# Weight transposes of the experts moved to the fourth batch and behind its projection

## The chip, the cores and the metric

The kernel runs on one core of a Trainium2 chip. The metric is the device time of one execution, in microseconds (us). Engines: PE is TensorE, DVE is VectorE, ACT is ScalarE, POOL is GpSimd, SP is SyncE, which here only issues DMAs.

## The reference

An attention block on x (4 batches of 1024 tokens, 128 wide) and a mixture of 8 experts (hidden width 512, each token goes to its 2 best experts), each with a layer norm ahead of it and one behind it, added to x:

```python
q = einsum('bsd,ed->bse', x, Wq) + bq          # k and v alike
qn, kn = _layer_norm(q), _layer_norm(k)
attn = sigmoid(einsum('bse,bte->bst', qn, kn) / sqrt(D) - log(S))
out = (einsum('bst,bte->bse', attn, v) @ Wo.T + bo) * layerscale
...
logits = einsum('bsh,eh->bse', x, gate_w) + expert_bias    # softmax, top_k of 2
h = gelu(einsum('bsh,ih->bsi', x, w_up[e]), approximate=False)
y = einsum('bsi,hi->bsh', h, w_down[e])
out = out + sparse_w[..., e:e + 1] * y
```

## The kernel before

The program has two stages. The **attention stage** goes over 32 score tiles, J = 0 to 31: batch b = J // 8, block j = J % 8 of 128 keys against all 1024 queries. A tile is six matmuls into `psS` (`scores`), a sigmoid on ACT (`probs`) and, one tile later, two matmuls that add probs times v to `psO` (`pv`). In a batch's last tile ACT copies `psO` to `oT`, and in the next batch, or behind tile 31 for the last, PE projects it (`pj`, three steps).

Between these, PE does **steps**: small groups of matmuls whose results go to one of two banks of `psW`, in turn, and are read from there by ACT, DVE or both. Kinds are `xT` (transposes of x), `qkv` (eight a batch, read by DVE), `kT`, `qT`, `pj` (read by DVE), `rt` (counts for the routing, read by DVE), and the subject here: `wu` (four transposes of one expert's up weights) and `wd` (four matmuls of its down weights with a centring matrix), both read by ACT into `wup` and `wdn`. A step waits until the step before the last, which had the same bank, has been read. There are 8 `wu` and 8 `wd`, one pair for each expert. All engines go through one list, `plan`, written in advance, and each takes its own part of it in order.

Expert weights come from HBM into `stage_up` and `stage_dn`, two buffers each. SP loads experts 0 and 1 at the start; `load_expert(e)` for e from 2 waits until step `wd` of expert e - 2 is done. Behind these loads, in the same queue of SP, stand the first four copies of `wup` into `w_tile` (`copy_weights`, which waits for the ACT copy of the last `wd`), and behind them the loads of sorted tokens (`load`, `xin`).

The **expert stage** takes tokens sorted by expert, in two halves of 39 tiles of 128 tokens (batches 0 and 1, batches 2 and 3). The order comes from the routing, which DVE works out for the first half in batches 2 and 3 (`CHOOSE` at tile 20, `rt` and `SLOTS` at tiles 24 and 25). Then POOL scatters the first half's rows to `sorted_x` with 32 indirect DMAs, one after the other, and SP loads them back tile by tile once all have landed. PE turns a tile (`turn_x`), does `up` and `down`, ACT the gelu, DVE the copy to `yo`, POOL the scatter of the results. A last part mixes and normalises.

A batch's steps: tile 0 has `qkv` 0 to 2 of the next batch behind its `pv`, tile 1 `qkv` 3 to 5, tile 2 `qkv` 6 and 7, tiles 3 and 4 `kT` and `qT`, tile 7 `xT`; the `pj` steps of the batch before stand in tiles 1 and 2, or 2 and 3 in the last batch. `weights_of` puts one weight step in each of the tiles 0, 1, 5 and 6, before the `pv`: experts 0 and 1 in batch 0, 2 and 3 in batch 1, and so on. In batch 2, `norm_n` of batch 1 stands on ACT in tile 5 and waits for statistics that DVE makes.

## Time and profile before

| what | value |
|---|---|
| median of 3 runs | 405.44 us (405.23 to 406.71) |
| the profiled execution, its own time | 407.63 us |
| its span, first to last instruction | 405.8 us |
| PE busy | 323.2 us, 80% |
| DVE busy | 219.1 us, 54% |
| ACT busy | 173.2 us, 43% |
| POOL busy | 145.3 us, 36% |
| mean granted TensorE clock | 0.928 of full speed |

The profiled execution takes 1.8 us more than its span, and is 2.2 us above the median. Busy shares are means over stages; what ends a stage is read from the waits of that stage and from the chain of work that ended last. A PE row counts every matmul of 32-bit data as two, so a step of four matmuls stands as x8, save the transposes of weights, which stand as x4.

### The profile page before, as it was taken

The numbers are of one execution on the slowest core, as the hardware profiler recorded it, in microseconds if no ns is written. First come the engines' busy times: TensorE is split into PE (matmuls) and PEld (weight loads), VectorE is DVE, ScalarE is ACT, GpSimd is POOL, SyncE is SP. The second block draws the span as 40 slices with busy tenths as digits, with TensorE's granted clock in tenths as the row PEclk, the third lists the DMA queues.
The fourth block names the chain that finished last, engine by engine and source line by source line (L and its number), as shares of the span: only waits on it lengthen the run. The fifth ranks groups of instructions, "written<-read, shape, count | busy, mean of one in ns | idle before, by whom it ended". The sixth has DMA issues, their size and how long they took to land.

```text
span 405.8 us, 7182 instructions
## 1 busy us (share of the span) xinstructions
PE 323.2 (80%) x1993; PEld 257.5 (63%) x1993; DVE 219.1 (54%) x1035; ACT 173.2 (43%) x398; POOL 145.3 (36%) x175
## 2 busy tenths in 40 slices
PE   4848999989998999996058999999999989992000
PEld 3425566556754666763058999999999979991000
DVE  3377664468956986883938511111211157672893
ACT  2365264416652556546034633344333433332540
POOL 3000000000000000677702777777777774553030
PEclk9996999999999999999559999999999999998555
DMA  5999601010101010114154666676876798646311
GB/s 126 293 180 195 110 0 54 0 52 1 53 0 53 2 52 1 42 68 141 53 82 151 210 219 226 218 229 215 206 233 225 230 316 282 202 148 194 112 52 52
DMA packets 66516, 53.52 MB, mean 132 GB/s; under 512 B 16328, under 2 KB 53200, under 8 KB 66480
## 3 DMA queue, kind: packets, MB, share of 16 engines
q1 hardware_dynamic: 61936, 43.70, 39.8%
q0 software_dynamic: 4544, 9.38, 7.1%
q8 instruction: 18, 0.29, 0.3%
q14 instruction: 18, 0.15, 0.1%
HBM read 15.95 MB, written 16.66 MB: 80 GB/s over the span
## 4 chain that ended last, share of the span: by engine, by line
PE 56%; DVE 15%; POOL 8%; ACT 8%; issue 6%; DMA 5%; SPq 1%; DVEq 0%; POOLq 0%
PE psO L781 16%; PE psS L772 16%; POOL sorted_x L499 7%; PE psO L756 7%; PE psW L707 3%; ACT QK L583 2%; PE psS L763 2%; DMA xin<-sorted_x 2%; DVE QK L961 2%; PE psS L667 2%; PE psS L665 2%; PE psS L666 2%; ACT probs L636 2%; PE psW L701 1%; PE psW L727 1%
## 5 line engine op out<-in xcount | busy, mean ns | idle before, releaser
L499 POOL DMA_INDIRECT sorted_x<-rec,slots x64 | 61.8, 966 | 179.6 <-DVEq L1043 160.7
L506 POOL DMA_INDIRECT results<-yo,rows x78 | 75.8, 971 | 47.3 <-DVE yo L1073 22.0
L600 ACT ACTIVATE probs<-psS 128x512 f32<-128x512 f32 x78 | 46.6, 597 | 91.9 <-PE psS L772 91.9
L781 PE MATMUL psO<-wdn,probs 128*128 x624 | 83.6, 277 | 2.6 <-ACT probs L600 1.3
L772 PE MATMUL psS<-xe,w_tile 128*128 128x128 f32 x624 | 83.8, 278 | 0.1
L781 PEld LDWEIGHTS psO<-wdn,probs 128*128 128x128 f32 x624 | 75.8, 192 | 5.1 <-issue 5.1
L772 PEld LDWEIGHTS psS<-xe,w_tile 128*128 128x128 f32 x624 | 77.2, 195 | 0.4 <-issue 0.4
L1073 DVE COPY yo<-psO 128x128 f32<-128x128 f32 x78 | 22.8, 292 | 94.1 <-PE psO L781 74.7
L636 ACT ACTIVATE probs<-psS,neg_log_s,r_k 128x1024 f32<-128x1024 f32 x32 | 38.5, 1202 | 58.4 <-PE psS L667 58.4
L756 PE MATMUL psO<-probs,v_gate 128*128 128x512 f32 x128 | 60.1, 593 | 0.9 <-ACT probs L636 0.9
L665 PE MATMUL psS<-qT_hi,kT_hi 128*128 128x512 f32 x64 | 38.0, 593 | 0.0
L763 PE MATMUL psS<-ident_gate,xin 128*128 128x128 f32 x78 | 21.9, 282 | 17.7 <-DMA xin<-sorted_x 17.7
L756 PEld LDWEIGHTS psO<-probs,v_gate 128*128 128x128 f32 x128 | 22.3, 190 | 18.1 <-issue 15.3
L707 PE MATMUL psW<-w_qkv,xT 128*128 128x392 f32 x64 | 28.9, 563 | 5.3 <-DVE v_gate L963 2.2
L603 ACT ACTIVATE xe<-psS 128x128 f32<-128x128 f32 x78 | 21.2, 272 | 18.5 <-PE psS L763 18.3
L961 DVE SCALAR_TENSOR_TENSOR QK<-psW,r_nx,b_row 128x256 f32<-128x256 f32 x32 | 15.5, 484 | 24.9 <-PE psW L707 23.9
L667 PE MATMUL psS<-qT_hi,kT_lo 128*128 128x512 f32 x64 | 25.6, 401 | 0.0
L666 PE MATMUL psS<-qT_lo,kT_hi 128*128 128x512 f32 x64 | 25.5, 398 | 0.0
L707 PEld LDWEIGHTS psW<-w_qkv,xT 128*128 128x128 f32 x64 | 11.3, 205 | 20.3 <-DVE v_gate L963 9.7
L763 PEld LDWEIGHTS psS<-ident_gate,xin 128*128 128x128 f32 x78 | 11.3, 145 | 18.7 <-issue 16.6
L666 PEld LDWEIGHTS psS<-qT_lo,kT_hi 128*128 128x128 f32 x64 | 12.4, 193 | 8.6 <-issue 6.7
L665 PEld LDWEIGHTS psS<-qT_hi,kT_hi 128*128 128x128 f32 x64 | 12.4, 193 | 8.6 <-issue 6.5
(195 smaller groups left out, 387.8 us busy)
## 6 DMA issues: line engine op xcount, KB each, us to landing
w_tile<-wup SPq DMA_DIRECT2D x78, 256.0 KB
sorted_x<-no_token SPq DMA_DIRECT2D x2, 2535.0 KB, 25.9
xin<-sorted_x SPq DMA_DIRECT2D x78, 64.0 KB
X<-in_L_attn_x_dram SPq DMA_DIRECT2D x4, 512.0 KB, 5.7
stage_up<-in_L_ffn_w_up_dram SPq DMA_DIRECT2D x8, 256.0 KB, 2.9
stage_dn<-in_L_ffn_w_down_dram SPq DMA_DIRECT2D x8, 256.0 KB, 3.1
QK<-results SPq DMA_DIRECT2D x4, 512.0 KB, 4.5
v_gate<-results SPq DMA_DIRECT2D x4, 512.0 KB, 6.2
```

The costliest lines, as they stand in the source:

```text
L499: pool.indirect_dma_start(xs[h][:, :], bass.IndirectOffsetOnAxis(ap=slots[:, h, c, t:t + 1], axis=0), rec[:, h * HT + t, :], None).then_in ...
L506: pool.indirect_dma_start(zs_dram[h][:, :], bass.IndirectOffsetOnAxis(ap=rows[:, h, i:i + 1], axis=0), yo[:, t % OUTS, :], None).then_inc( ...
L600: act.activation(hT[:, t % 2, :], psU[:, t % 2, :], ACT.Gelu).then_inc(hT_ready, 1)
L636: act.activation(probs[:, J % 2, :], psS[:, J % 2, :], ACT.Sigmoid, bias=neg_log_s[:, 0:1], scale=r_k[:, b % 2, j:j + 1]).then_inc(probs_r ...
L665: pe.matmul(dst, lhs[0], rhs[0], start=True, stop=False)
L666: pe.matmul(dst, lhs[0], rhs[1], start=False, stop=False)
L667: return pe.matmul(dst, lhs[1], rhs[0], start=False, stop=True)
L707: ins = pe.matmul(W[:, 0:3 * P + E], xT[:, g * P:(g + 1) * P], w_qkv[:, :], start=True, stop=True)
L756: ins = pe.matmul(psO[:, cols], V[:, b % 2, j, :], probs[:, J % 2, cols], start=(j == 0), stop=(j == BT - 1))
L763: pe.transpose(psX[:, t % 2, :], xin[:, t % XINS, :], ident[:, :]).then_inc(xT_done, 1)
L772: ins = pe.matmul(psU[:, t % 2, part], w_tile[:, t % RING, part], xe[:, t % 2, :], start=True, stop=True)
L781: ins = pe.matmul(psY[:, t % 2, :], hT[:, t % 2, c * P:(c + 1) * P], w, start=(c == 0), stop=(c == IC - 1))
```

## The change

Weight steps no longer stand in the first three batches. In the fourth, each of its eight tiles has one, at the place in the tile where they stood before: `wu` and `wd` of experts 0 to 3. Those of experts 4 to 7 follow the three `pj` steps behind tile 31, ahead of the first expert tile. The order of the experts and the buffers stay. `NJ` is only defined earlier, which moves later lines by one.

```diff
         def weights_of(J):
 
-            b, j = divmod(J, BT)
-            n = {0: 0, 1: 1, 5: 2, 6: 3}.get(j)
-            return [] if n is None else [("wu" if n % 2 == 0 else "wd", 2 * b + n // 2, 0)]
+            n = J - (NJ - BT)
+            return [] if n < 0 else [("wu" if n % 2 == 0 else "wd", n // 2, 0)]
...
         plan += [("step", NJ, ("pj", B - 1, g)) for g in range(3)]
+        plan += [("step", NJ, (kind, e, 0)) for e in range(BT // 2, E) for kind in ("wu", "wd")]
```

What each engine finds in its queue. First PE in tile 9 of batch 1 (and so in tiles 1 and 17), behind its six score matmuls. `oT` is a `pj` step, `w_qkv` the three `qkv` steps, `stage_dn` the `wd` step, `psO` the `pv`. Before:

```order
L719 MATMUL psW<-ident_gate,oT 128x136 [waits oT_ready,dve_drained]
L719 MATMUL psW<-ident_gate,oT 128x136 x2
L707 MATMUL psW<-w_qkv,xT 128x392 [waits dve_drained] x3
L727 MATMUL psW<-centre,stage_dn 128x128 [waits dn_loaded0,dve_drained]
L727 MATMUL psW<-centre,stage_dn 128x128 x3
L756 MATMUL psO<-probs,v_gate 128x512 [waits oT_ready,probs_ready]
L756 MATMUL psO<-probs,v_gate 128x512
```

The same place now:

```order
L720 MATMUL psW<-ident_gate,oT 128x136 [waits oT_ready,dve_drained]
L720 MATMUL psW<-ident_gate,oT 128x136 x2
L708 MATMUL psW<-w_qkv,xT 128x392 [waits dve_drained] x3
L757 MATMUL psO<-probs,v_gate 128x512 [waits oT_ready,probs_ready]
L757 MATMUL psO<-probs,v_gate 128x512
```

The `wd` step and its wait for DVE (`dve_drained`) are gone, and `pv` follows the last `qkv`.

Next PE behind the last `pv`, from the third `pj` step on. Before, the first expert tile (`xin`) comes at once:

```order
L719 MATMUL psW<-ident_gate,oT 128x136 [waits oT_ready,dve_drained]
L719 MATMUL psW<-ident_gate,oT 128x136
L763 MATMUL psS<-ident_gate,xin 128x128 [waits act_drained,xin_loaded0,probs_ready,oT_ready]
L763 MATMUL psS<-ident_gate,xin 128x128 [waits xin_loaded1]
L772 MATMUL psS<-xe,w_tile 128x128 [waits xe_ready,w_copied0]
```

Now, the steps of experts 4 and 5, behind which those of 6 and 7 stand with the same waits as those of 5 (in buffer 0, then 1):

```order
L720 MATMUL psW<-ident_gate,oT 128x136 [waits oT_ready,dve_drained]
L720 MATMUL psW<-ident_gate,oT 128x136
L724 MATMUL psW<-ident_gate,stage_up 128x128 [waits up_loaded0,dve_drained]
L724 MATMUL psW<-ident_gate,stage_up 128x128 x3
L728 MATMUL psW<-centre,stage_dn 128x128 [waits dn_loaded0,dve_drained]
L728 MATMUL psW<-centre,stage_dn 128x128 x3
L724 MATMUL psW<-ident_gate,stage_up 128x128 [waits up_loaded1,act_drained]
L728 MATMUL psW<-centre,stage_dn 128x128 [waits dn_loaded1,act_drained]
```

Eight steps with waits for DVE, ACT and the loads now stand between the projection and the first expert tile.

Last ACT at the end of batch 3, from the sigmoid of tile 31 on. Before:

```order
L636 ACTIVATE probs<-psS,neg_log_s,r_k 128x1024 [waits pv_done,scores_done]
L590 ACTIVATE rec<-X,r_nx 128x128 [waits n_std]
L590 ACTIVATE rec<-X,r_nx 128x128 x7
L643 ACTIVATE oT<-psO,b_proj 128x1024 [waits step_done,pv_done]
L647 ACT_TABLE_LOAD
```

Now:

```order
L637 ACTIVATE probs<-psS,neg_log_s,r_k 128x1024 [waits pv_done,scores_done]
L572 ACTIVATE wdn<-psW 128x512 [waits step_done]
L591 ACTIVATE rec<-X,r_nx 128x128 [waits n_std]
L591 ACTIVATE rec<-X,r_nx 128x128 x7
L644 ACTIVATE oT<-psO,b_proj 128x1024 [waits step_done,pv_done]
L570 ACTIVATE wup<-psW 128x512 [waits step_done]
L572 ACTIVATE wdn<-psW 128x512 [waits step_done]
```

A copy of `wdn` has come ahead of `rec` and `oT`, and eight copies behind `oT`, ahead of the table load for the gelu. SP's queue has the same rows in the same order; the six loads of experts 2 to 7 and the copy of `wup` behind them only wait for steps that come later.

## Rows read from the trace of the kernel before

**Rows 1.** Chain that ended last (start us, us, what): POOL's scatter, first load behind it
```profile
163.24 1.19 POOL sorted_x L499
...
205.26 1.92 DMA xin<-sorted_x
```

**Rows 2.** Timeline (start us, us, engine, line, tiles, count [idle before]), PE: `pv` 27 to 30
```profile
169.12 1.88 PE L756 MATMUL psO<-probs,v_gate 128*128 128x512 f32 x4
...
172.23 1.88 PE L756 MATMUL psO<-probs,v_gate 128*128 128x512 f32 x4
...
175.77 1.88 PE L756 MATMUL psO<-probs,v_gate 128*128 128x512 f32 x4
...
179.76 1.88 PE L756 MATMUL psO<-probs,v_gate 128*128 128x512 f32 x4
```

**Rows 3.** Timeline, PE: last `qkv` and `pv` of tiles 9 and 10
```profile
82.53 0.93 PE L707 MATMUL psW<-w_qkv,xT 128*128 128x392 f32 x2 [0.62 <-DVE v_gate L963]
...
84.86 1.88 PE L756 MATMUL psO<-probs,v_gate 128*128 128x512 f32 x4
...
90.81 0.93 PE L707 MATMUL psW<-w_qkv,xT 128*128 128x392 f32 x2 [0.31 <-DVE proj_gate L979]
91.57 1.88 PE L756 MATMUL psO<-probs,v_gate 128*128 128x512 f32 x4
```

**Rows 4.** Timeline, DVE: first `qkv` of tile 0, `pj` of tile 10
```profile
38.56 0.48 DVE L961 SCALAR_TENSOR_TENSOR QK<-psW,r_nx,b_row 128x256 f32<-128x256 f32 x1
...
88.94 0.58 DVE L979 COPY proj_gate<-psW 128x408 f32<-128x408 f32 x1 [3.24 <-PE psW L719]
```

**Rows 5.** Timeline, ACT in tile 21, PE in tile 23, DVE behind `rt` in tile 24
```profile
148.65 3.19 ACT L590 ACTIVATE rec<-X,r_nx 128x128 f32<-128x128 f32 x8 [2.33 <-DVEq L882]
...
152.99 1.98 PE L756 MATMUL psO<-probs,v_gate 128*128 128x512 f32 x4 [0.86 <-ACT probs L636]
...
157.27 0.29 DVE L989 COPY ra<-psW 128x128 f32<-128x128 f32 x1 [3.02 <-PE psW L732]
```

**Rows 6.** Timeline: the last batch's `pj` on PE, its second and third copy on DVE
```profile
188.49 2.41 PE L719 MATMUL psW<-ident_gate,oT 128*128 128x136 f32 x16 [2.03 <-ACT oT L643]
...
190.91 0.58 DVE L979 COPY proj_gate<-psW 128x408 f32<-128x408 f32 x1
...
192.29 0.44 DVE L979 COPY proj_gate<-psW 128x272 f32<-128x272 f32 x1
```

**Rows 7.** Time to landing of `stage_up`, then of `stage_dn`, over 8 loads each
```profile
DMA to landing us min/median/max: 2.5/2.9/5.8
...
DMA to landing us min/median/max: 2.9/3.1/6.0
```

**Rows 8.** Timeline: last copy of `wdn` on ACT, SP's issues, PE's first expert tile
```profile
180.18 0.59 ACT L571 ACTIVATE wdn<-psW 128x512 f32<-128x512 f32 x1
...
180.96 2.90 SPq L438 DMA_DIRECT2D w_tile<-wup  x4
...
205.26 1.77 SPq L411 DMA_DIRECT2D xin<-sorted_x  x4
...
207.31 0.79 PE L763 MATMUL psS<-ident_gate,xin 128*128 128x128 f32 x2 [16.41 <-DMA xin<-sorted_x]
```

**Rows 9.** Windows (us; PE, PEld, DVE, ACT, POOL busy (count); PEclk, DMA share, GB/s)
```profile
185.00:186.00 1.00, 1.00 (x4) 0.38 (x2) 0.00 (x0) 1.00 (x4) 0.93 (x1) 1.00 0.86 304
186.00:187.00 1.00, 0.47 (x2) 0.00 (x0) 0.00 (x0) 1.00 (x4) 0.70 (x2) 1.00 0.23 71
...
192.00:194.00 2.00, 0.00 (x0) 0.00 (x0) 1.81 (x12) 0.00 (x0) 1.39 (x3) 1.00 0.12 37
194.00:196.00 2.00, 0.00 (x0) 0.00 (x0) 1.67 (x10) 0.00 (x0) 1.70 (x2) 0.50 0.21 67
```

**Rows 10.** Timeline, PE: four matmuls of `up` with the clock at 0.50 and at 1.00
```profile
208.22 2.05 PE L772 MATMUL psS<-xe,w_tile 128*128 128x128 f32 x8
...
212.55 1.06 PE L772 MATMUL psS<-xe,w_tile 128*128 128x128 f32 x8
```

More of the change, by code:

```diff
@@ L276, in own_work @@
                     6 + later - int(b == HB): [("norm_n", b - 1)]}
+        NJ = B * BT
         CHOOSE = ("choose_first", "choose_second", "choose_both")
```

## The prediction

> **What bounds the kernel now.** I read the chain that ended last first. From 163 to 207 us it isn't PE but POOL: 32 indirect scatters of the first half, which start at 163.24 us, and the load behind them, issued at 205.26 us [rows 1]. PE has finished the last projection at 190.9 us and starts the first expert tile at 207.31 us, after 16.4 us of waiting for that load [rows 6, 8]. So between the two stages PE has a hole, and two things decide where it ends: when the scatter can start (the first half's routing, behind `rt` in tile 24) and, in the changed kernel, when the weights are ready. On both sides of the hole PE is what paces: in the attention stage the timeline of PE has no wait in most tiles, and a weight step lengthens its tile. From `pv` to `pv` a tile with nothing in it takes 172.23 - 169.12 = 3.11 us, one with a `wu` 3.54, one with a `wd` 3.99 [rows 2]. So a `wu` costs 0.43 us and a `wd` 0.88, 1.31 a pair. In the expert stage PE goes on without a pause of note, and everything in it follows from its start. The change therefore has to be read as a shift of 207.31 us.
>
> **Part 1, twelve steps leave the first three batches.** Tile by tile:
> - Tiles 5, 6, 13 and 14 hold plain `wu` and `wd`, PE never waits there: 2 x 1.31 = 2.6 us.
> - Tiles 8 and 16 hold a `wu` ahead of the `pv` and the first `qkv`: 2 x 0.43 = 0.9 us.
> - Tiles 1, 9 and 17 hold a `wd` between the last `qkv` and the `pv`. There it costs more, since it also waits for DVE to empty a bank. In tile 10 a `pv` follows its `qkv` at 91.57 - 90.81 = 0.76 us, in tile 9 at 84.86 - 82.53 = 2.33 us [rows 3]. The difference is 1.57 us, three times: 4.7 us. DVE could take this back, since the `qkv` of these tiles keep it busy; but it stands idle for 3.24 us before the next thing it is given, the `pj` of tile 10 [rows 4], so 1.57 us fits. There is one such idle time in tile 2 and in tile 18 too.
> - Tile 0: its `wu` costs nearly nothing to lose. DVE works on the statistics of x until it takes the first `qkv` at 38.56 us without any idle time [rows 4], so the chain there is DVE's: 0.1 us.
> - Tiles 21 and 22: nothing. ACT waits there 2.33 us for DVE's statistics, with the sigmoid behind it, and PE waits 0.86 us for that sigmoid [rows 5]. Taking 1.31 us of steps off PE only makes this wait longer.
>
> Sum: 2.6 + 0.9 + 4.7 + 0.1 = 8.3 us. `rt` in tile 24 was late by PE's doing (DVE idle 3.02 us before its result [rows 5]) and comes 8.3 us earlier, and with it the scatter, whose 32 issues don't change. By this bound alone the expert stage starts at 207.3 - 8.3 = 199.0 us. Bounds of this part: 3.6 us if the three 1.57 us are lost to DVE, 9.6 us if tiles 21 and 22 give theirs.
>
> **Part 2, batch 3 has eight steps in place of four.** Before the last scores come two `wu` and one `wd` more, 1.7 us. The `wd` of tile 31 runs beside a PE wait of 2.03 us for `oT` [rows 6], but its copy of 0.59 us [rows 8] stands on ACT ahead of `rec` and `oT`, which ACT does back to back, so `pj` is late by 0.6 us more. The projection, before at 188.49 us, starts at 188.5 - 8.3 + 1.7 + 0.6 = 182.5 us; I call this p. The four loads that these steps need (experts 2 to 5) are issued by `wd` steps two tiles or more ahead; a tile is over 3 us, a load lands in 2.9 to 3.1 us [rows 7]: no wait in batch 3.
>
> **Part 3, eight steps behind the projection.** From p on, as before: DVE has emptied the second `pj` bank at p + 3.0 and the third at p + 4.2 us (190.91 + 0.58 and 192.29 + 0.44 less 188.49 [rows 6]). So `wu` 4 starts at p + 3.0, `wd` 4 at p + 4.2 and ends at p + 5.4 (1.2 us each for a `wd` with its start-up, 1.06 by rows 10). The bank then goes through ACT (0.6 us): `wu` 5, and `wd` 5 from p + 6.1 to p + 7.3. Experts 6 and 7 aren't there yet: their loads wait for `wd` 4 and `wd` 5. `stage_up` of expert 7 is issued at p + 7.35, `stage_dn` 0.4 us later, and lands after 3.1 us [rows 7], at p + 10.9. `wd` 7 ends at p + 12.0, its copy at p + 12.7 [rows 8], and SP issues the first copy to `w_tile` at p + 12.9, its turn being 0.2 us behind ACT [rows 8]. In the kernel before this issue is long over (180.96 us) and nobody waits for it; now it is on the path, with the loads of `xin` behind it: 2.9 us for four issues, then `xin`. Alone, `xin` is in PE 2.05 us after its issue (205.26 to 207.31), which gives p + 12.9 + 2.9 + 2.05 = p + 17.9. But the four copies move 1 MB; they keep the DMA engines full until 186.1 us, 5.2 us after the first issue [rows 8, 9], and `xin` is queued behind. I take 5.5 us, between 4.95 and 6.5: **the first expert tile at p + 18.4 = 200.9 us**, 6.4 us earlier than before. The scatter's own bound (199.0) is covered by this by 1.9 us.
>
> On the last choice the Trainium skill speaks too: its page DMA: Bandwidth & Descriptors, section Queues, rings and completion order, has each DMA engine take the descriptors of one ring in order. By that rule `xin` waits for the copies (5.5 us), without it 4.95; the trace before has no case of `xin` behind four copies.
>
> **What stays beside it.** The table load for the gelu, 1.3 us on ACT, comes behind the last `wdn` copy and is over before `xin` lands. DVE's last-batch work starts with `pj` and so moves with p by 6.0 us, nearly as much as the expert tiles, and its first result needed by PE comes two tiles later. The clock is at 0.50 at the first expert tiles before (it fell in the window from 194 us, 3 us after PE's last work [rows 9]); in the new kernel PE also stands idle for over 6 us ahead of them, so these tiles cost the same.
>
> **Sum.** -6.4 us on the profiled execution's 407.63 us gives 401.2. It is 2.2 us above the median of the runs, which I use: 405.44 - 6.4 = **399.0 us**.
>
> **Rivals.**
> - *The weights are ready in time after all, the scatter ends last.* The loads may overlap better and `xin` may pass the copies, but 1.9 us would have to go. Then 405.4 - 8.3 = **397.1 us**. Against it: the chain of part 3 has few slack terms.
> - *TensorE at half clock behind the projection.* PE works there in bursts with gaps. The clock stayed at 1.00 until over 3 us of idleness and was 0.50 after [rows 9]; my gaps are below 2 us until `wd` 7, so I expect 1.00. At 0.50 four matmuls take 2.05 in place of 1.06 us [rows 10]; `wd` 4, `wd` 5 and `wd` 7 are on the path, so 3 x 1.0 and 0.5 for a `wu`, 3.5 us: **402.5 us**. The Trainium skill, TensorE: Matmul & The Clock Gate, Part 1, section What's actually happening, says that "the default state is throttled, and activity releases the throttle", which is for this rival, as PE is less active here than in the tiles. No stretch of the trace before has such bursts.
> - *DVE takes back the three 1.57 us.* Then part 1 is 3.6 us, p = 187.2, the start 205.6 us, **403.7 us**. Against it speak the 3.2 us of idle time [rows 4].
> - *Slower: loads and copies meet the scatter.* The last 20 issues of POOL run beside the loads of experts 6 and 7 and the four copies, on the same 16 DMA engines, and these are now all in the path. The longest landings in this trace are 5.8 and 6.0 us, 2.9 more than the median [rows 7]. With that on both loads, one after the other (5.8 us), and the copies at half their rate (5.3 us), the start comes at 212.0: **410.1 us**. It is slower than before once 6.4 us are added. Against: the scatter alone uses a tenth to a fifth of the DMA engines [rows 9], and the four copies of the kernel before ran beside it, too.
> - *It doesn't do what it says:* the expert stage is held by something that doesn't move with its start, **405.4 us**. Nothing in the chain says so.
>
> **Chances.** Forecast (398 to 400.5) 0.56, scatter last 0.12, half clock 0.12, DVE 0.08, slower 0.07, no effect 0.05. What a measurement can tell from no change is about 0.5%, 2.0 us, so faster means below 403.4: 0.56 + 0.12 + 0.12 = 0.80; the same: 0.13; slower: 0.07. The range takes in the first three cases and ends where DVE's begins: 396.8 to 402.7 us.
>
> **What would show it.** In the new profile: `pv` to `pv` of 3.1 us in tiles 5, 6, 13 and 14; the scatter's first issue near 155 us; `pj` near 182.5 us; PE waits of about 1 us for a load before the steps of experts 6 and 7; the first `w_tile` issue near 195.4 us and the first expert tile near 200.9 us, waiting for `xin` whose scatter landed earlier. I am wrong if the scatter starts later than 157 us (part 1), if `pj` is late against it (part 2), or if from `pj` to the first expert tile it is not 18 to 19 us (part 3). From then on the two traces should differ by a constant.

## The result and the profile after

| | before | after |
|---|---|---|
| median of 20 runs each | 405.77 us (402.34 to 410.00) | 402.30 us (399.74 to 406.02) |
| ratio, 95% interval | | 0.9922 [0.9898, 0.9946] |
| profiled execution, its own time | 407.63 us | 399.82 us |
| its span | 405.8 us | 397.9 us |
| mean granted TensorE clock | 0.928 | 0.933 |

The ratio leaves out the executions that took over 1.5% longer than the fastest of their kernel, two of before and one of after. The changed kernel is faster by 3.2 us (0.0078 x 405.6), with bounds of 2.2 and 4.1. The forecast was 6.4 us, twice as much. The direction is right and the time, 402.3, is near the upper end of the range. Two later comparisons of the same kernel gave 0.9897 and 0.9920 (after_again, after_third).

The two profiled executions differ by 7.9 us in span, more than twice the effect, and their rows seem to confirm the forecast. Timeline of after: the scatter on POOL, the projection on PE, the last `wdn` copy on ACT, SP's issues, the first expert tile.

```profile
154.20 1.19 POOL L500 DMA_INDIRECT sorted_x<-rec,slots  x1 [149.36 <-DVEq L1044]
...
182.22 2.41 PE L720 MATMUL psW<-ident_gate,oT 128*128 128x136 f32 x16 [1.61 <-ACT oT L644]
...
195.25 0.60 ACT L572 ACTIVATE wdn<-psW 128x512 f32<-128x512 f32 x1 [0.55 <-PE psW L728]
...
196.04 2.90 SPq L439 DMA_DIRECT2D w_tile<-wup  x4
...
198.98 2.04 SPq L412 DMA_DIRECT2D xin<-sorted_x  x4
...
201.16 0.98 PE L764 MATMUL psS<-ident_gate,xin 128*128 128x128 f32 x2 [5.94 <-DMA xin<-sorted_x]
```

The first expert tile starts at 201.16 us against 207.31 [rows 8], 6.15 us earlier, and the forecast had 200.9; the projection at 182.22, the forecast 182.5. But a part of that has nothing to do with the change. Here is the first sigmoid, of tile 0, in the timeline of ACT: first the trace of before, then that of after.

```profile
37.21 1.21 ACT L636 ACTIVATE probs<-psS,neg_log_s,r_k 128x1024 f32<-128x1024 f32 x1 [0.40 <-PE psS L667]
```

```profile
34.57 1.20 ACT L637 ACTIVATE probs<-psS,neg_log_s,r_k 128x1024 f32<-128x1024 f32 x1
```

It lies ahead of everything that the change could move, and yet it differs by 2.6 us. Over the 14 traces of this study it stands anywhere from 34.6 to 37.2 us, at 37.21 and 35.69 for one and the same kernel (before). So I measure from it. The table has the stretches between starts of sigmoids (tiles 0, 8, 16, 24, from the timelines of ACT), the start of the last projection and the first expert tile, in us. The kernels below after_third are those of the experiments:

| kernel | 0 to 8 | 8 to 16 | 16 to 24 | 24 to `pj` | `pj` to expert tile | sum |
|---|---|---|---|---|---|---|
| before | 36.3 | 41.3 | 41.6 | 32.1 | 18.8 | 170.1 |
| before_again | 36.6 | 41.3 | 41.6 | 32.1 | 18.6 | 170.2 |
| forecast | 33.3 | 38.0 | 39.6 | 34.4 | 18.4 | 163.7 |
| after | 33.6 | 38.0 | **41.2** | **34.9** | **18.9** | 166.6 |
| after_again | 33.4 | 38.0 | 41.2 | 34.9 | 19.2 | 166.8 |
| after_third | 33.8 | 38.0 | 41.3 | 34.9 | 18.7 | 166.6 |
| after_filled | 33.2 | 38.0 | 39.6 | 34.9 | 19.3 | 165.0 |
| pair_first | 33.4 | 38.0 | 39.6 | 34.0 | 20.2 | 165.2 |
| pair_back | 33.2 | 38.0 | 39.6 | 34.9 | 16.9 | 162.6 |
| pair_back_again | 33.5 | 38.0 | 39.6 | 34.9 | 16.7 | 162.7 |
| pair_back_early | 33.4 | 38.0 | 39.6 | 34.9 | 16.3 | 162.2 |
| xin_early | 33.2 | 38.0 | 39.6 | 34.9 | 16.3 | 162.0 |
| packed | 33.6 | 38.0 | 41.2 | 43.7 | 8.6 | 165.1 |
| pair_out | 36.5 | 41.3 | 41.6 | 34.0 | 17.0 | 170.4 |
| hole_only | 36.3 | 41.3 | 39.6 | 29.6 | 21.1 | 167.8 |

Seen so, the first expert tile gains 170.1 - 166.6 = 3.5 us, which agrees with what the runs measured (3.2, between 2.2 and 4.1). 2.9 us of the forecast are missing, and the table says where: 1.6 us between tiles 16 and 24, 0.5 up to the projection, 0.5 behind it, 0.3 in batch 0.

**Where the forecast held.** Tile 9 of after, last `qkv` and `pv` on PE, then the `pj` of tile 10 on DVE:

```profile
76.77 0.93 PE L708 MATMUL psW<-w_qkv,xT 128*128 128x392 f32 x2 [0.62 <-DVE v_gate L964]
77.53 1.88 PE L757 MATMUL psO<-probs,v_gate 128*128 128x512 f32 x4
...
81.60 0.58 DVE L980 COPY proj_gate<-psW 128x408 f32<-128x408 f32 x1 [1.68 <-PE psW L720]
```

`pv` follows its `qkv` at 0.76 us, 1.57 us closer than before, and DVE's idle time ahead of `pj` has gone from 3.24 to 1.68 us, by 1.56 [rows 3, 4]. DVE took nothing back.

**Tile 23.** The page's slices of after (40 of 10 us) hold an 8 at 139 to 149 us, in a stage of nines:

```profile
PEclk9987999999999989999979999999999999996555
```

Timeline of PE, two `pv` and the next `wu`, the first `pv` behind the long ACT wait:

```profile
142.31 2.91 PE L757 MATMUL psO<-probs,v_gate 128*128 128x512 f32 x4 [2.17 <-ACT probs L637]
...
147.16 0.60 PE L724 MATMUL psW<-ident_gate,stage_up 128*128 128x128 f32 x4
...
148.04 1.88 PE L757 MATMUL psO<-probs,v_gate 128*128 128x512 f32 x4
```

And the windows of 1 us around it (PE, PEld, DVE, ACT, POOL busy with counts, then PEclk, DMA share, GB/s):

```profile
141.00:142.00 1.00, 0.00 (x0) 0.00 (x0) 0.90 (x4) 1.00 (x2) 0.00 (x0) 1.00 0.00 0
142.00:143.00 1.00, 0.69 (x2) 0.46 (x3) 0.90 (x4) 1.00 (x2) 0.00 (x0) 1.00 0.00 0
143.00:144.00 1.00, 1.00 (x3) 0.36 (x2) 0.51 (x3) 0.34 (x1) 0.00 (x0) 0.61 0.03 8
144.00:145.00 1.00, 1.00 (x3) 0.33 (x1) 0.00 (x0) 0.00 (x0) 0.00 (x0) 0.50 0.07 16
145.00:146.00 1.00, 1.00 (x4) 0.79 (x3) 0.00 (x0) 0.00 (x0) 0.00 (x0) 0.50 0.00 0
146.00:147.00 1.00, 1.00 (x5) 0.79 (x4) 0.00 (x0) 0.00 (x0) 0.00 (x0) 0.68 0.00 0
```

With the pair gone from tiles 21 and 22, PE waits 2.17 us in place of 0.86 [rows 5], as foretold. What was not foretold stands behind it: PE is busy without a gap, but from 143 to 147 us the granted clock is 0.61, 0.50, 0.50 and 0.68, so down at its 1.2 GHz level. The lost shares add up to 0.39 + 0.50 + 0.50 + 0.32 = 1.7 us, the 1.6 us of the table.

**Tile 27.** Timeline of PE: the second group of `pj` in before, which its `pv` follows at 169.12 us [rows 2]; then in after the same group, the `wd` that the change put behind it, and the `pv`.

```profile
167.96 1.32 PE L719 MATMUL psW<-ident_gate,oT 128*128 128x136 f32 x10
```

```profile
159.37 1.32 PE L720 MATMUL psW<-ident_gate,oT 128*128 128x136 f32 x10
160.97 1.16 PE L728 MATMUL psW<-centre,stage_dn 128*128 128x128 f32 x8 [0.28 <-DVE proj_gate L980]
161.96 1.88 PE L757 MATMUL psO<-probs,v_gate 128*128 128x512 f32 x4
```

From `pj` to `pv` it is 2.59 us; before, in the tile without a step, it was 169.12 - 167.96 = 1.16. This `wd` costs 1.43 us, not 0.88: it waits for DVE to empty a `pj` bank.

**Behind the projection.** Timeline of PE, of SP's issues and of one copy on ACT in after:

```profile
185.28 0.65 PE L724 MATMUL psW<-ident_gate,stage_up 128*128 128x128 f32 x4 [0.65 <-DVE proj_gate L980]
186.51 1.16 PE L728 MATMUL psW<-centre,stage_dn 128*128 128x128 f32 x8 [0.58 <-DVE proj_gate L980]
...
188.11 0.51 SPq L377 DMA_DIRECT2D stage_dn<-in_L_ffn_w_down_dram  x1
...
189.54 0.37 SPq L376 DMA_DIRECT2D stage_up<-in_L_ffn_w_up_dram  x1
...
191.38 0.60 ACT L570 ACTIVATE wup<-psW 128x512 f32<-128x512 f32 x1 [1.23 <-PE psW L724]
...
191.66 1.13 PE L728 MATMUL psW<-centre,stage_dn 128*128 128x128 f32 x8 [0.32 <-DMA stage_dn<-in_L_ffn_w_down_dram]
...
193.44 0.63 PE L724 MATMUL psW<-ident_gate,stage_up 128*128 128x128 f32 x4 [0.65 <-ACT wdn L572]
194.09 1.13 PE L728 MATMUL psW<-centre,stage_dn 128*128 128x128 f32 x8
```

With p = 182.22: `wu` 4 at p + 3.1 and `wd` 4 at p + 4.3, as worked out (3.0, 4.2). The load of `stage_up` for expert 7 is issued at p + 7.3, as worked out too. But `wu` 7 starts only 3.90 us later (189.54 to 193.44), behind 0.65 us of waiting, so `wd` 7 starts at p + 11.9, where I had 10.9, and the first copy to `w_tile` is issued at p + 13.8 and not at p + 12.9. From there to the first expert tile it is 5.12 us (196.04 to 201.16), not 5.5.

What does `wu` 7 wait for? The profile names ACT's copy of `wd` 6, which happens to end at the same moment, but that copy empties the other bank. The bank of `wu` 7 is that of `wu` 6, empty from 191.98 us on (191.38 + 0.60). What is left is its load. In after_third the profile names it at the same place:

```profile
194.50 0.63 PE L724 MATMUL psW<-ident_gate,stage_up 128*128 128x128 f32 x4 [0.52 <-DMA stage_up<-in_L_ffn_w_up_dram]
```

From the issue of this load to `wu` 7 it is 3.65 us in after_third, 3.90 in after and 4.21 in after_again, and from `pj` to the first expert tile 18.7, 18.9 and 19.2 us: the one grows as the other does. The loads of expert 7 landed in 3.8 and 4.0 us in after, those of expert 6, issued 1.8 us ahead of them, in 2.9 and 3.4.

### The profile page after: what moved, and what is told of

Its sections match the earlier page's. It is cut to its first block, busy times and chain, and to the rows that moved or that the text cites. A ratio compares the mean times of both kernels' runs of the same rounds, so it can differ in the third digit from the quotient of the medians.

```text
span 397.9 us, 7182 instructions
## 1 busy us (share of the span) xinstructions
PE 322.6 (81%) x1993; PEld 257.9 (65%) x1993; DVE 219.8 (55%) x1035; ACT 173.8 (44%) x398; POOL 145.3 (37%) x175
## 4 chain that ended last, share of the span: by engine, by line
PE 61%; DVE 16%; ACT 9%; DMA 6%; issue 4%; SPq 3%; POOL 0%; DVEq 0%
PE psO L782 15%; PE psS L773 15%; PE psO L757 11%; PE psW L708 3%; PE psS L666 3%; PE psS L668 3%; PE psS L667 3%; DMA xin<-sorted_x 2%; DVE QK L962 2%; ACT QK L584 2%; PE psS L764 2%; ACT probs L637 2%; PE psW L728 2%; DVE scrap L1117 2%; ACT rec L591 1%
## 5 line engine op out<-in xcount | busy, mean ns | idle before, releaser
L757 PE MATMUL psO<-probs,v_gate 128*128 128x512 f32 x128 | 61.0, 601 | 2.2 <-ACT probs L637 2.2
L757 PEld LDWEIGHTS psO<-probs,v_gate 128*128 128x128 f32 x128 | 23.1, 191 | 20.8 <-issue 15.8
L708 PE MATMUL psW<-w_qkv,xT 128*128 128x392 f32 x64 | 26.8, 523 | 6.1 <-DVE v_gate L964 3.6
L708 PEld LDWEIGHTS psW<-w_qkv,xT 128*128 128x128 f32 x64 | 10.4, 188 | 20.2 <-DVE v_gate L964 11.3
```

The lines of the kernel that those rows point to most:

```text
L708: ins = pe.matmul(W[:, 0:3 * P + E], xT[:, g * P:(g + 1) * P], w_qkv[:, :], start=True, stop=True)
L757: ins = pe.matmul(psO[:, cols], V[:, b % 2, j, :], probs[:, J % 2, cols], start=(j == 0), stop=(j == BT - 1))
```

## Experiments

The ratio of each is to runs of the kernel before on the same chip, with its 95% interval.

### before_again and after_again: how far two traces can be trusted

Both kernels, unchanged.

> The kernel before, unchanged, as a control: ratio 1.000. Its profile should again have the first expert tile at 207.3 us of the span (everything ahead of it is paced by fixed work). Theory A (the expert stage's length varies from run to run, by instruction and load stalls, in both kernels alike): from the first expert tile to the end of the span it is not 198.5 us again but somewhere from 195 to 201. Theory B (that stage is constant in this kernel): 198.5 again, within 0.5.

> The changed kernel, unchanged. Its first profile had the first expert tile at 201.2 us, 6.1 us earlier than before, but the medians of 20 runs differ by 3.5 us only. Theory A (the shift of 6.1 us is in every run, the rest is the spread of the expert stage): the first tile at 201.2 again, ratio 0.985. Theory C (the loads and copies now on the path vary): the first tile somewhere between 201 and 206, with the wait ahead of the steps of experts 6 and 7 or ahead of xin longer than the 1.2 and 5.9 us of the first profile, ratio 0.992. Theory D (the shift holds, but the expert stage behind it has become longer by some 2 to 3 us): the first tile at 201.2, more than 198 us from it to the end, ratio 0.992.

Measured: before_again 405.81 us, ratio 0.9978 [0.9947, 1.0008], span 404.5; after_again 402.13 us, 0.9897 [0.9867, 0.9928], span 398.9. In before_again the first expert tile came at 205.88 us and not at the expected 207.3: the time ahead of the first sigmoid had moved by 1.5 us. From the expert tile to the end it was 198.6 us, after 198.5, as theory B had it. In after_again the tile came at 201.45 us with 197.4 us behind it. Counted from the first sigmoid, the stretches of one kernel repeat within 0.5 us and their sums within 0.2 (table). In after_again the clock fell in tile 23 as in after. The projection of before_again shows something else; timeline of PE, then the windows:

```profile
187.29 2.95 PE L719 MATMUL psW<-ident_gate,oT 128*128 128x136 f32 x16 [2.02 <-ACT oT L643]
```

```profile
188.00:189.00 1.00, 1.00 (x8) 1.00 (x8) 0.63 (x2) 0.65 (x2) 0.69 (x2) 0.68 0.08 25
189.00:190.00 1.00, 1.00 (x6) 0.93 (x5) 0.96 (x7) 0.00 (x0) 0.87 (x1) 0.50 0.21 67
```

The kernel before, too, can drop to the lower level there, behind a wait of 2.02 us; the trace of the prediction [rows 6, 9] had the same wait and kept 1.00.

### packed: everything in batch 3, nothing behind the projection

```diff
-            b, j = divmod(J, BT)
-            n = {0: 0, 1: 1, 5: 2, 6: 3}.get(j)
-            return [] if n is None else [("wu" if n % 2 == 0 else "wd", 2 * b + n // 2, 0)]
+            n = J - (NJ - BT)
+            return [] if n < 0 else [("wu", n, 0), ("wd", n, 0)]
```

> All sixteen weight steps in the fourth batch, a wu and a wd of the same expert in each of its tiles, none behind the projection. The scatter starts as in the changed kernel (154.2 us), the projection comes at about 188 us, and no load or copy is left behind it, so the first expert tile waits for the scatter alone: 207.3 - 8.3 to 9.0 = 198.3 to 199.0 us. Theory A: time 405.4 - 8.6, ratio 0.979. Theory C: the same, and its spread is no larger than before's. Theory D: the start at 198.7, but the time shows 2 to 3 us less gain than that, ratio 0.985.

Measured: 406.25 us, 1.0012 [0.9982, 1.0041], no gain, where 0.985 or less was expected. The expert tiles did start early, 165.1 us behind the first sigmoid, only 8.6 us behind the projection. Timeline of PE and ACT in packed:

```profile
209.98 1.19 PE L781 MATMUL psO<-wdn,probs 128*128 x8 [1.85 <-ACT probs L600]
213.90 0.76 PE L731 MATMUL psW<-chosen,before 128*128 128x128 f32 x2 [2.73 <-DVEq L1019]
...
216.84 0.60 ACT L600 ACTIVATE probs<-psS 128x512 f32<-128x512 f32 x1 [4.86 <-PE psS L772]
```

PE waits 2.73 us for DVE at the second half's counts, where it waits 1.78 in before and 1.71 in after, and ACT stands for 4.86 us before one gelu. From the first expert tile to the end it is 201.8 us, 3.3 more than in before, so that of the 5.0 us gained 1.8 are left in the trace; in the median of the runs nothing is. The granted clock is at 0.50 from 213 to 219 us there. DVE's last-batch work begins with the projection, and PE has three tiles of experts to do until it needs the first result. In before and after the 19 us between the two hide the greater part of that work. Here 8.6 us don't. My prediction had written that DVE's last-batch work "starts with `pj` and so moves with p". That is so, and its other side shows now: the start of the experts can't come closer to the projection for nothing.

### xin_early: the first loads of tokens not behind four copies

```diff
-            for t in range(RING):
-                copy_weights(t)
-            for t in range(XLEAD):
+            copy_weights(0)
+            load(0)
+            for t in range(1, RING):
                 load(t)
+                copy_weights(t)
+            load(RING)
```

> The changed kernel with SP's queue in another order: one copy to w_tile, then loads of xin and copies in turn, where four copies stood ahead of four loads. The term of 5.1 us between the first w_tile issue and PE's first expert tile (196.04 to 201.16) should become about 2.7 (0.6 for one issue, 2.05 for a landing): first expert tile at 198.7 to 199, where the scatter's own bound stands. Theory A: ratio 0.979. Theory C: as A, with less spread than the changed kernel. Theory D: ratio 0.985. If xin had not been queued behind the copies but slow for its own sake, the start stays near 201.

Measured: 400.51 us, 0.9868 [0.9815, 0.9921]. Timeline of SP and PE in xin_early:

```profile
196.15 0.58 SPq L439 DMA_DIRECT2D w_tile<-wup  x1
196.78 1.07 SPq L412 DMA_DIRECT2D xin<-sorted_x  x2
...
198.98 0.78 PE L766 MATMUL psS<-ident_gate,xin 128*128 128x128 f32 x2 [3.66 <-DMA xin<-sorted_x]
...
208.66 0.33 PE L766 MATMUL psS<-ident_gate,xin 128*128 128x128 f32 x1 [2.59 <-DMA xin<-sorted_x]
```

From the first copy to the first expert tile it is 2.83 us in place of 5.12. The 2.3 us are the three issues (some 0.7 us each), for `xin` itself takes 2.20 us from its issue to PE here and 2.18 in after, behind four copies. But PE then waits 2.59 us in the fifth expert tile, whose `xin` stands behind the load `goes_to`, and the ratio is not the 0.979 of theory A. And this trace, with the same code up to there and the same 2.17 us of waiting in tile 23, kept the clock at 1.00: 39.6 us from tile 16 to 24. It is the same work with the same wait as in after, so the 1.6 us there are the clock's, and not those of DVE's or ACT's chain.

### hole_only: no steps in batches 2 and 3, experts 4 to 7 behind the projection

```diff
-            return [] if n is None else [("wu" if n % 2 == 0 else "wd", 2 * b + n // 2, 0)]
+            return [] if n is None or b > 1 else [("wu" if n % 2 == 0 else "wd", 2 * b + n // 2, 0)]
...
+        plan += [("step", NJ, (kind, e, 0)) for e in range(BT // 2, E) for kind in ("wu", "wd")]
```

> Experts 0 to 3 where the kernel before has them (batches 0 and 1), experts 4 to 7 behind the projection, batches 2 and 3 without weight steps: the eight steps put into the hole, and little else. My theory (the scatter decides when the expert stage starts, so filling the hole is worth nothing unless the scatter starts earlier): the scatter starts 2.4 us earlier than before (tiles 16, 17 and 24 are shorter) if the clock holds in tile 23, 0.8 us if it falls there; first expert tile at 168 to 169.5 us behind the first sigmoid (170.1 before), ratio 0.994 to 0.998. Rival (the end of PE's work in the attention stage decides): PE has 8 steps, 5.2 us, less ahead of the projection, ratio 0.987.

Measured: 406.84 us, 1.0003 [0.9973, 1.0033]. Its trace gains 2.3 us up to the first expert tile: tiles 16 and 17 give 2.0 us and tile 24 0.4, which the scatter passes on (it starts 123.5 us behind the first sigmoid, and the expert tile follows it at 44.3 us, as at 44.1 in before). So here the scatter ends last, and what batch 3 saved (29.6 us against 32.1) went into PE's wait. Timeline of PE in tile 23, and the window behind it:

```profile
150.50 1.98 PE L758 MATMUL psO<-probs,v_gate 128*128 128x512 f32 x4 [2.16 <-ACT probs L638]
```

```profile
152.00:153.00 1.00, 1.00 (x5) 0.65 (x4) 0.00 (x0) 0.00 (x0) 0.00 (x0) 1.00 0.00 0
```

Here the clock did fall later, behind the projection, from 193.3 to 196.6 us, after PE had waited 1.27 and 0.91 us for loads. The `wd` there takes 2.05 us:

```profile
193.60 2.05 PE L729 MATMUL psW<-centre,stage_dn 128*128 128x128 f32 x8 [0.91 <-DMA stage_dn<-in_L_ffn_w_down_dram]
```

It costs nothing in this trace, since the scatter ends last.

The trace was not typical of its runs: of the 12, four have a mean clock of 0.933 or 0.937 (the profiled one among them; 405.5 us on average), eight 0.923 to 0.927 (407.1 us). That the eight lost their clock in tile 23 or longer behind the projection would fit, but no trace shows it.

### pair_out: only the pair of tiles 21 and 22 is moved

```diff
+            if J in (21, 22):
+                return []
+            if J in (26, 27):
+                return [("wu" if J == 26 else "wd", 5, 0)]
```

> The kernel before with one pair (expert 5) taken out of tiles 21 and 22, where PE waits anyway, and put into tiles 26 and 27. PE has no more to do ahead of the scatter than before, rather less. Clock theory: PE's wait in tile 23 grows from 0.86 to 2.2 us, the clock falls to 0.50 there, and the scatter starts 1.6 us later relative to the first sigmoid (127.7 in place of 126.1), first expert tile 171.7, ratio 1.004. Rival (no such cost): 126.1 and 170.1, ratio 1.000.

Measured: 407.04 us, 1.0011 [0.998, 1.0043]. Timeline of PE, tile 23:

```profile
151.97 1.98 PE L760 MATMUL psO<-probs,v_gate 128*128 128x512 f32 x4 [2.16 <-ACT probs L640]
```

The wait grew from 0.86 to 2.16 us, by the pair's 1.3, and the stretch stayed at 41.6 us: taking the pair away gains nothing, as the prediction said. The clock stayed at 1.00, so what the clock theory expected did not come in this trace. Tiles 26 and 27 cost 34.0 - 32.1 = 1.9 us, but the first expert tile moved by 0.3 at most: here, as in before, the scatter sets it (44.1 us behind its own start in both), and the later projection goes into PE's wait.

### pair_back: the change, but with expert 0 back in tiles 21 and 22

```diff
+            if J in (21, 22):
+                return [("wu" if J == 21 else "wd", 0, 0)]
-            n = J - (NJ - BT)
-            return [] if n < 0 else [("wu" if n % 2 == 0 else "wd", n // 2, 0)]
+            n = J - (NJ - BT) + 2
+            return [] if n < 2 else [("wu" if n % 2 == 0 else "wd", n // 2, 0)]
...
-        plan += [("step", NJ, (kind, e, 0)) for e in range(BT // 2, E) for kind in ("wu", "wd")]
+        plan += [("step", NJ, (kind, e, 0)) for e in range(BT // 2 + 1, E) for kind in ("wu", "wd")]
```

> The changed kernel with the steps of expert 0 in tiles 21 and 22, where PE waits for a sigmoid anyway, experts 1 to 4 in batch 3, and three pairs in place of four behind the projection. Clock theory: in the changed kernel PE waits 2.17 us in tile 23 (0.86 before), the granted clock falls to 0.50 from 143.4 us for some 3.5 us, and this costs 1.6 us of the routing's start; with the pair back in the wait it stays at 1.00, and from the sigmoid of tile 16 to that of tile 24 it is 39.6 us, not 41.2; from the first sigmoid to the scatter 117.8 us (119.6 in the changed kernel, 126.1 before). Behind the projection one load fewer is on the path: 17 us from it to the first expert tile in place of 18.9. First expert tile 162.6 us behind the first sigmoid (166.7, and 170.1 before), ratio 0.982. Rival, that the 1.6 us is lost to DVE's or ACT's chain and not to the clock: tile 16 to 24 stays 41.2, and the ratio is 0.986.

> pair_back once more, since its ratio of 0.981 rests on 6 runs and its trace showed only 162.6 us to the first expert tile, 4.0 less than the changed kernel, 7.5 less than before (0.9815). Expected 0.982. If the first batch was lucky: 0.986, which its whole trace (362.2 us behind the first sigmoid against 368.5 and 368.8 before: 0.984) would allow.

Measured: 398.73 us, 0.9807 [0.9768, 0.9847], and again 399.04 us, 0.9836 [0.9794, 0.9879]. This is the fastest version, by about 7 us against before and by 3 to 4 against the change. Timeline of PE and SP in pair_back_again:

```profile
190.01 1.13 PE L730 MATMUL psW<-centre,stage_dn 128*128 128x128 f32 x8 [0.15 <-DMA stage_dn<-in_L_ffn_w_down_dram]
...
191.97 2.89 SPq L441 DMA_DIRECT2D w_tile<-wup  x4
...
197.32 0.78 PE L766 MATMUL psS<-ident_gate,xin 128*128 128x128 f32 x2 [6.19 <-DMA xin<-sorted_x]
```

By the table the pair takes nothing of its own in tiles 21 and 22 (39.6 us, the forecast for none there), keeps the clock, and shortens the chain behind the projection by two steps, 18.9 to 16.7 or 16.9 us. 1.6 + 2.1 us make 3.7 of the 4.0 that lie between after and pair_back at the first expert tile.

### pair_back_early: the same, with SP's order changed too

```diff
-            for t in range(RING):
-                copy_weights(t)
-            for t in range(XLEAD):
-                load(t)
+            copy_weights(0)
+            load(0)
+            load(1)
+            copy_weights(1)
+            load(2)
+            copy_weights(2)
+            load(4)
+            load(3)
+            copy_weights(3)
```

> The same with SP's queue in another order: copy 0, xin 0 and 1, copy 1, xin 2, copy 2, xin 4, xin 3 with its list of places, copy 3. From the first w_tile issue to PE's first expert tile about 2.9 us in place of 5.1, as with xin_early, and no wait of 2.6 us for the fifth xin, which stood behind the list there. Then the scatter ends last: first expert tile 162 us behind the first sigmoid at the earliest; ratio 0.980 to 0.982. If DVE's last-batch work becomes the bound, the gaps between the first gelus grow by 2 us or more and the ratio stays at 0.985.

Measured: 400.88 us, 0.9859 [0.9817, 0.9901]: not faster than pair_back. The scatter ends last, as expected, but the expert tile comes 0.4 us earlier only (162.2), and three tiles later PE waits. Timeline of DVE and PE:

```profile
204.41 0.20 DVE L1086 TENSOR_TENSOR rows_f<-goes_to,tile_first 128x39 f32<-128x39 f32 x1 [0.96 <-DMA goes_to<-sorted_x]
...
207.79 0.46 PE L739 MATMUL psW<-chosen,before 128*128 128x128 f32 x2 [2.84 <-DVEq L1027]
```

DVE waits for `goes_to`, which its row operations need, ahead of the second half's choice; PE waits 2.84 us for that choice (1.71 in after, 1.78 in pair_back). As in packed, what came of the earlier token load is paid back here.

### after_third, after_filled, pair_first: is it the wait, and what does it cost?

after_third is the changed kernel. after_filled adds useless work to it:

```diff
+            if J in (21, 22):
+                return [("wu" if J == 21 else "wd", 0, 1)]
```

pair_first moves expert 0 as in pair_back, but leaves tiles 30 and 31 empty and the eight steps behind the projection:

```diff
+            if J in (21, 22):
+                return [("wu" if J == 21 else "wd", 0, 0)]
-            n = J - (NJ - BT)
-            return [] if n < 0 else [("wu" if n % 2 == 0 else "wd", n // 2, 0)]
+            n = J - (NJ - BT) + 2
+            return [] if n < 2 or J >= 30 else [("wu" if n % 2 == 0 else "wd", n // 2, 0)]
```

> The changed kernel once more. Two estimates so far: ratio 0.992 and 0.990 to the kernel before; expected 0.991. In tile 23 PE waits 2.2 us for the sigmoid. In the traces with such a wait the granted clock fell to 0.50 behind it in three (this kernel twice, and the one with all steps in batch 3) and stayed at 1.00 in three (xin_early, hole_only, pair_out). Where it falls, sigmoid 16 to sigmoid 24 takes 41.2 us, where not, 39.6 us. Either is open here; first expert tile 166.7 us behind the first sigmoid if it falls, 165.1 if not.

> The changed kernel with useless work added: expert 0's wu and wd are done once more in tiles 21 and 22 (PE 1.3 us, two copies of 0.6 us on ACT), and again in batch 3 as before. Clock theory: PE's wait in tile 23 is 0.86 us again, the clock stays at 1.00 there, the added work lies in the wait and costs nothing: sigmoid 16 to 24 takes 39.6 us in place of 41.2, the first expert tile comes 165.1 us behind the first sigmoid in place of 166.7, and the kernel is faster than the changed one although it does more: ratio to the kernel before 0.987 if the fall is in nearly every execution of the changed kernel, 0.989 if in half of them. Rival, the fall has nothing to do with the length of the wait: the clock falls here as well, 41.2 us, ratio 0.991. Second rival, the added work costs its time: 42.5 us, ratio 0.994.

> The changed kernel with expert 0's pair in tiles 21 and 22 and nothing in its place: batch 3 has experts 1 to 3 in tiles 24 to 29, none in 30 and 31, experts 4 to 7 stand behind the projection as in the change. It lies between the changed kernel and pair_back and tells whether the shorter chain behind the projection is what pair_back gains. Clock theory and the prediction's prices: no fall in tile 23 (-1.6 us), one pair less in batch 3 (-1.3 us), so the projection at 147.6 - 2.9 = 144.7 us behind the first sigmoid, 19.0 us from there to the first expert tile: 163.7 us, ratio 0.984. Rival, only the chain behind the projection counts: 19.0 us as well but no gain ahead of it from the pair in tiles 21 and 22: 165.4 us, ratio 0.988. If instead the scatter ends last, it comes at 117.7 + 44.4 = 162.1 us, earlier, so it doesn't.

Measured: after_third 402.50 us, 0.9920 [0.9887, 0.9952]; after_filled 401.80 us, 0.9908 [0.9873, 0.9943]; pair_first 401.31 us, 0.9891 [0.9849, 0.9934]. Tile 23 in the timeline of PE, first of after_third, then of after_filled:

```profile
143.56 3.68 PE L757 MATMUL psO<-probs,v_gate 128*128 128x512 f32 x4 [2.17 <-ACT probs L637]
```

```profile
144.18 1.98 PE L759 MATMUL psO<-probs,v_gate 128*128 128x512 f32 x4 [0.85 <-ACT probs L639]
```

With 1.3 us of useless matmuls the wait is short again, `pv` takes 1.98 us in place of 3.68, the stretch is 39.6 us and not 41.3, and the expert tile comes at 165.0 and not at 166.6, both just as expected. In the traces more work is faster. In the times it isn't shown: 401.8 and 402.5 us, with intervals that overlap. The second rival, that the added work costs its 1.3 us, is excluded by the trace.

pair_first reached the projection 145.0 us behind the first sigmoid, as expected (144.7), but took 20.2 us from there and not 19.0. Timeline of PE in pair_first, then windows:

```profile
179.63 2.95 PE L722 MATMUL psW<-ident_gate,oT 128*128 128x136 f32 x16 [2.03 <-ACT oT L646]
...
183.92 2.08 PE L730 MATMUL psW<-centre,stage_dn 128*128 128x128 f32 x8
```

```profile
181.00:182.00 1.00, 1.00 (x6) 0.79 (x5) 0.96 (x7) 0.00 (x0) 0.69 (x2) 0.50 0.13 42
```

The `wd` takes 2.08 us and not 1.16: here the rival of the half clock behind the projection came true, from 181 to over 187 us, and cost some 1.2 us. Without a `wd` copy in ACT's queue ahead of `rec`, PE waits 2.03 us for `oT` and not 1.61.

## Why the forecast was half right

**Shown.** The expert stage starts earlier because PE has less to do ahead of the scatter. 8 to 16 gained the forecast 3.3 us exactly, three times over; the plain prices of `wu` and `wd`, the 1.57 us of a `wd` between `qkv` and `pv`, and DVE's idle time that takes them in were right. The chain of Part 3 is the one that ends last, through expert 7's loads and with `xin` waited for at 201.16 us, and the scatter's bound is covered. The first expert tile moved by 3.5 us, and the time by 3.2. The scatter starts 119.6 us behind the first sigmoid against 126.0, so 6.4 us earlier and not 8.3. None of the signs of being wrong that the prediction named showed this: two were times from the start of the span, where this trace was 2.6 us early for another reason, and the third, the stretch behind `pj`, stayed within its 18 to 19 us.

**The step that failed** is the last bullet of Part 1, "Tiles 21 and 22: nothing. [...] Taking 1.31 us of steps off PE only makes this wait longer." The wait did get longer, by just that much. "Only" was wrong. I treated the wait as empty time and asked for the clock only behind the projection. By what PE did just ahead, the 14 traces give:

| PE's wait, place | traces | clock fell behind it in |
|---|---|---|
| 0.85 or 0.86 us, tile 23 | 7 | 0 |
| 1.61 or 1.66 us, projection | 9 | 0 |
| 2.02 or 2.03 us, projection | 5 | 2 |
| 2.16 or 2.17 us, tile 23 | 7 | 4, among them all 3 of the changed kernel |

Where it falls, the stretch from tile 16 to 24 takes 1.6 us more, since PE, though busy, gets 1.2 GHz for a while. That this is what the fall costs is shown: packed and the three traces of the change have it and take 41.2 or 41.3 us, and xin_early, with the same steps and the same wait, does not have it and takes 39.6, the forecast's figure. That the pair's absence lets the clock fall is likely but rests on few traces: with the pair in tiles 21 and 22, also when its work is useless as in after_filled, it fell in none of 7, without it in 4 of 7. If the pair made no difference, all four falls would come in the seven without it once in 29 times. These runs can't tell whether the longer wait or the missing matmuls do it, as each pair taken away does both. And the length of one wait does not decide: it held in three of seven at 2.17 us and fell in hole_only behind 1.27 and 0.91 us.

How often it falls in an execution without a trace isn't known. If always, after_filled should be at 0.987, against about 0.991 for the change. It was 0.9908, with an interval from 0.9873 on, which speaks against a fall in every execution, but barely, and does not show one in half of them. The Trainium skill, TensorE: Matmul & The Clock Gate, Part 1, section What's actually happening, says of the rise of the clock at a kernel's start that it comes after more matmuls in one run of the same kernel than in another. Of the fall in tile 23 the traces show a like thing: it came in all three traces of the change and not in xin_early, which has the same code up to there.

**Terms that were too small.** These are sizes within right mechanisms:
- Part 2: three steps more before the last scores cost 2.3 us, not 1.7, because I priced the `wd` of tile 27 by a plain tile, though it stands behind `pj` as the `wd` of tile 9 stood behind `qkv`. It is the same wait for a `psW` bank that I had counted three times in Part 1. ACT's part behind tile 31 was right (0.5 us for 0.6): sum 2.8 us against 2.3, of which 0.55 are tile 27.
- Part 3: 18.9 us (18.7 to 19.2) against 18.4. The chain ran through the loads of expert 7, as I had it, but I priced them by the median of all loads, 2.9 and 3.1 us to landing, and they took 3.8 and 4.0. That gave +0.9; the four copies with `xin` behind gave -0.4 (5.12 for 5.5). From its issue to PE, `xin` takes 2.16 to 2.57 us in the seven traces in which four copies stand right ahead of it, 2.20 behind one, and 1.89 to 2.05 in the six in which SP waits for the scatter first. So the copies cost it something, but in the change it is nearer to my 2.05 us than to the 2.6 that I took. The Trainium skill's rule that a DMA engine takes the descriptors of a ring in order (DMA: Bandwidth & Descriptors, Queues, rings and completion order) would make `xin` wait for the copies; the times agree in their direction, and no row shows that wait by itself.
- Batch 0 gained 2.7 us in place of 3.0, within what before and before_again differ by there (36.3 and 36.6).

Sum of the misses: 1.6 + 0.5 + 0.5 + 0.3 = 2.9 us, from 6.4 to 3.5.

**The rivals.** The scatter last: no, it is covered; it did end last in hole_only. Half clock behind the projection: no in the three traces of the change (wait of 1.61 us), yes in pair_first, and for a part in hole_only. DVE takes the 1.57 us back: excluded by the 1.68 us that it still idles. The slower copies and loads: in small. The median landings rose from 2.9 to 3.3 us (`stage_up`) and from 3.1 to 3.7 (`stage_dn`), and the 0.9 us of Part 3 are of this kind, far from the 11.1 us of that rival. What slows the second pair of loads is not shown. That something doesn't move with the stage's start: not in after, but in packed and pair_back_early, where DVE's choice for the second half did hold it.

**Left open.** Why the time up to the first sigmoid varies by 2.6 us. From the first expert tile to the end, the traces of one kernel differ by more (196.7, 197.4 and 201.3 us in those of the change), so that half of the program adds to the scatter of times, and I didn't follow it. Why hole_only's median shows none of the 2.3 us of its trace.

## What to carry to other kernels

A wait of TensorE isn't always free to grow: a step that lies in a wait costs nothing, and taking it out can cost more than the step, as tile 23 did in four of seven traces with 1.6 us for 1.3. So of work that is moved, leave alone what is hidden where it stands: of sixteen steps it paid to leave two in tiles 21 and 22, which in the traces kept the clock (1.6 us) and took two steps out of the chain behind the projection (2.1 us). A profile's name for what ended a wait is a guess when two things end together; the program's own waits and a second trace settle it, as at `wu` 7. And compare two traces from an event that the change can't touch: here 2.6 of 7.9 us lay ahead of it, and made a forecast of 6.4 look confirmed.

## What the hardware showed that I had not expected

- The granted clock fell behind a PE wait of 2.17 us within a stage in which PE is otherwise busy, for over 3 us of full work, and behind waits of 2.02 us at the projection. In hole_only it fell behind two waits of 1.27 and 0.91 us. In the trace before it was seen to fall only after 3 us of idleness.
- The same code with the same wait loses the clock in one execution and keeps it in the next: 4 of 7 at 2.17 us.
- A 64 KB load from DRAM (`xin`) reached PE 2.16 to 2.57 us after its issue with four copies of 256 KB right ahead of it in the queue, 2.20 with one, and 1.89 to 2.05 with none right ahead; what cost more was SP's issuing of them, about 0.7 us each.
- Two 256 KB loads issued 1.8 us behind two others took longer to land: 3.5 to 4.1 and 3.8 to 4.3 us in the three traces of the change, after 2.9 to 3.0 and 3.3 to 3.7 for the first two.
